# Cross-attention and a quantised feed-forward block: Q and K kept on chip in fp32, four heads at once in 32-row groups

**Profiler page.** How to read it: one execution, slowest core, us unless ns; L and a number is a source line. 1 busy time by engine, 2 the same in 40 slices (tenths; PEclk the granted TensorE clock), 3 DMA queues, 4 the chain that set the end, 5 groups by cost and what they waited for, 6 DMA issues and landing times.

```text
span 202.3 us, 2800 instructions; the slowest of 8 cores (195.0 to 202.3 us)
## 1 busy us (share of the span) xinstructions
PE 151.0 (75%) x1011; PEld 73.8 (36%) x1011; DVE 125.7 (62%) x304; ACT 91.8 (45%) x119; POOL 47.2 (23%) x53
## 2 busy tenths in 40 slices
PE   7076799000899940199994799999999489689794
PEld 2023246000654310034341634443443178245573
DVE  2387378200477991039696179799899528948970
ACT  0033587000529950069996079656599322221230
POOL 6095235000051460000933110200002003002800
PEclk9757999755599995569999799999999958789999
DMA  4988157998441699511000000000000000000000
GB/s 104 238 228 331 18 178 168 192 150 174 139 133 67 123 173 185 143 62 40 0 3 5 6 0 3 0 2 3 0 0 3 5 6 2 26 0 0 28 29 26
DMA packets 7028, 15.14 MB, mean 75 GB/s; under 512 B 968, under 2 KB 4056, under 8 KB 6620
## 3 DMA queue, kind: packets, MB, share of 16 engines
q1 hardware_dynamic: 7004, 14.85, 30.6%
HBM read 11.95 MB, written 2.90 MB: 73 GB/s over the span
## 4 chain that ended last, share of the span: by engine, by line
PE 47%; DMA 18%; SPq 15%; DVE 8%; issue 5%; POOL 3%; ACT 1%; POOLq 0%; DVEq 0%
PE score L877 22%; SPq L256 15%; PE o_ps L877 14%; DMA q_aug<-c_scr 7%; DMA q_scr<-qpart 7%; PE bankC L877 6%; DMA xres<-x 3%; PE bankA L877 3%; DVE xn L595 3%; PE score L1003 1%; POOL wgu_raw L442 1%; POOL wgu_raw L440 1%; DVE stat L651 1%; PE score L890 1%; DVE qsc L551 1%
## 5 line engine op out<-in xcount | busy, mean ns | idle before, releaser
L488 ACT ACTIVATE prob<-score 128x1024 f32<-128x1024 f32 x64 | 65.4, 1024 | 43.6 <-PE score L877 39.8
L877 PE MATMUL score<-q_aug,k_aug 97*128 97x256 bf16 x256 | 41.3, 287 | 27.4 <-DMA q_aug<-c_scr 27.1
L877 PEld LDWEIGHTS score<-q_aug,k_aug 97*128 97x128 bf16 x256 | 20.7, 101 | 57.2 <-DMA q_aug<-c_scr 28.0
L877 PE MATMUL o_ps<-prob,v_aug 128*17 128x256 f32 x512 | 40.7, 392 | 0.1
L877 PE MATMUL score<-cT,wkT 128*128 128x512 f32 x16 | 10.4, 798 | 5.7 <-DMA bk<-b_k 5.7
L877 PEld LDWEIGHTS o_ps<-prob,v_aug 128*17 128x17 f32 x512 | 8.6, 96 | 16.5 <-issue 13.0
L551 DVE TENSOR_REDUCE wsc<-wgu_raw 128x44 f32<-128x704 f32 x4 | 3.4, 881 | 17.4 <-DMA wgu_raw<-w_gate_up 17.4
L718 DVE TENSOR_TENSOR oc<-oT,oden 32x128 f32<-32x128 f32 (+1 forms) x36 | 13.5, 376 | 0.7
L712 DVE STREAM_TRANSPOSE oT<-o_ps 128x256 f32<-128x256 f32 (+1 forms) x9 | 3.7, 413 | 16.3 <-PE o_ps L877 16.2
L405 POOL TENSOR_TENSOR wgu_raw<-wgu_raw,wrs 128x704 f32<-128x704 f32 x4 | 6.0, 1508 | 27.9 <-DVE wrs L679 27.9
L410 POOL TENSOR_TENSOR wgu_raw<-wgu_raw,wsc 128x704 f32<-128x704 f32 x4 | 6.7, 1688 | 24.3 <-DVE wgu_raw L568 24.3
(11 more groups left out here) (186 smaller groups left out, 236.5 us busy)
## 6 DMA issues: line engine op xcount, KB each, us to landing
k_scr<-kpart SPq DMA_DIRECT2D x6, 256.0 KB
k_aug<-k_scr SPq DMA_DIRECT2D x4, 384.0 KB
wgu_raw<-w_gate_up SPq DMA_DIRECT2D x2, 704.0 KB, 20.5
cT<-ctx_t SPq DMA_DIRECT2D x2, 512.0 KB, 9.3
mask_half<-mask SPq DMA_DIRECT2D x1, 1024.0 KB, 10.4
prob<-mask SPq DMA_DIRECT2D x1, 1024.0 KB, 12.2
k_aug<-k_scr SPq DMA_DIRECT2D x4, 256.0 KB
q_scr<-qpart SPq DMA_DIRECT2D x6, 128.0 KB
```

Source lines behind the costliest of these rows:

```text
L488: nc.scalar.activation(prob[:, s % NPROB], score[s % 2][:], ACT.Exp, scale=DK ** -0.5).then_inc(exp_done, 1)
L877: return nc.tensor.matmul(out, lhsT, rhs, start=start, stop=stop)
```

**Starting point.**

| | before |
|---|---|
| time, median of 3 runs | 201.2 us (201.12 to 204.46) |
| span of the profiled execution, slowest core | 202.3 us (cores from 195.0 to 202.3) |
| busy: TensorE / VectorE / ScalarE / GpSimd | 151.0 / 125.7 / 91.8 / 47.2 us |
| last product with V in the loop ends | 159.2 us |
| chain that ended last | TensorE 47%, DMA 18%, SyncE's queue 15%, VectorE 8% |

**Reference program.**

```python
def proj(x, w, b):
    return (x @ w.T + b).reshape(B, -1, H, D_K).transpose(0, 2, 1, 3)
q, k, v = proj(layernorm(x), w_q, b_q), proj(ctx, w_k, b_k), proj(ctx, w_v, b_v)
scores = einsum('bhqd,bhkd->bhqk', q, k) / sqrt(D_K)
scores = where(mask == 0, -1e9, scores)              # the mask given is all ones
x = x + (softmax(scores) @ v) @ w_o.T + b_o
# feed-forward; every operand of a product is rounded to FP4 in blocks of 16
def fp4_quant_dequant(x):
    scale = maximum(max(abs(block)) / 6.0, 1e-12)
    return GRID[searchsorted(MID, abs(block / scale))] * sign(block) * scale
h = layernorm(x)
x = x + fp4_linear(silu(fp4_linear(h, w_gate)) * fp4_linear(h, w_up), w_down)
```

**Modification.**

- Q and K stay in SBUF in fp32 (`kT`, `qf`); no parts, no scratch memory. 32 partitions hold two heads; `parity` makes two copies of Q in which one of the two is zeroed, so a score product reads 32 rows, and four products (four heads) use the four row groups of TensorE.
- A set is four heads, 128 keys and all 512 queries; there are 32 sets. Scores go round a ring of six PSUM banks, two banks to an exponential. One output bank serves all groups; there were two. The softmax shift comes as the bias of the exponential, from one broadcast product.
- V's projection and the second half of Q's and K's run inside the loop. The FP4 rounding of the weights runs on VectorE alone, between the copies of the loop. The mask is looked at on VectorE instead of ScalarE.
- All feed-forward tiles stand behind the loop; VectorE runs them in order. Loads are laid out by the host in the order of the partitions, and some are issued by ScalarE.

```diff
-            def load_rows(g):
-
-                hs, m = slice(GH * g, GH * (g + 1)), g // (G // MT)
-                rows = [sum(PAIRS[:e]) * DK for e in range(NPART + 1)]
-                sp.wait_ge(k_stored[m], 16 * NPART)
-                for e, n in enumerate(PAIRS):
-                    load(k_aug[rows[e]:rows[e + 1], hs, :], k_scr[0:n, :, hs, :].rearrange("e d h n -> (e d) h n"), aug_ready[g])
-                sp.wait_ge(q_stored[m], 16 * NPART)
-                for e, n in enumerate(PAIRS):
-
-                    src = q_scr[e, :, hs, :].rearrange("d h n -> d (h n)").unsqueeze(0).to_broadcast([n, DK, GH * S])
-                    load(q_aug[rows[e]:rows[e + 1], hs, :].rearrange("p h n -> p (h n)"), src, aug_ready[g])
-                sp.wait_ge(c_stored[m], 16)
-                load(q_aug[KROWS:KAUG, hs, :], c_scr[hs].unsqueeze(0), aug_ready[g])
...
+    GH = P // 32
+    G = MT * PAR
+    SETS = G * KT
+    RING = 6
+    NPROB = 3
...
+    F_STEPS = [("op", 0), ("op", 1), ("op", 2), ("op", 3), ("tq", 0)] + gate_up(0) + [("tq", 1)] + gate_up(1) + turned(0) + \
+        [("dn", 0), ("tq", 2)] + gate_up(2) + turned(1) + [("dn", 1), ("tq", 3)] + gate_up(3) + turned(2) + [("dn", 2)] + \
+        turned(3) + [("dn", 3)]
...
+        score = pb("score", [P, RING, S])
+        o_ps, bankM = pb("o_ps", [P, S]), pb("bankM", [P, 512])
...
+            for s in range(2 * SETS):
+                t, p = divmod(s, 2)
+                m, par = divmod(t // KT, PAR)
+                act.wait_ge(qk_done, t + 1)
+                if s % (2 * KT * PAR) == 0:
+                    act.wait_ge(b_ready, m + 1)
+                if t >= NPROB:
+                    act.wait_ge(pv_done, t - NPROB + 1)
+                u = 2 * (s % (RING // 2))
+                nc.scalar.activation(prob[:, t % NPROB, 2 * p:2 * p + 2, :], score[:, u:u + 2, :], ACT.Exp, scale=SCALE,
+                                     bias=bsh[:, m, 2 * p + par:2 * p + par + 1]).then_inc(exp_done, 1)
...
+            def weight(ks):
+                u = ks[0] // 2
+                dve.wait_ge(wgu_loaded[u] if u < 2 else wd_loaded, 16)
+                tiles = []
+                for i, k in enumerate(ks):
+                    b, nb, raw, _ = piece(k)
+                    tiles.append((raw, wsc[:, b:b + nb], wrs[:, b:b + nb], qm[:, i, 0:raw.shape[1]], (1.0 / 6.0, UNTIE)))
+                rounded(tiles, dve_chain)
+                count[0] += len(ks)
+                dve.wait_ge(dve_chain, count[0])
+                for k in ks:
+                    _, _, raw, dst = piece(k)
+                    nc.vector.transpose(dst, raw).then_inc(wgu_ready if k < NWP else wd_ready, 1)
...
+            def parity(m):
+                for par in range(PAR):
+                    nc.vector.tensor_scalar(qz[:, m, par, :], qf[:, m, :], pm[:, par:par + 1], None, ALU.mult).then_inc(qz_ready, 1)
...
+            def keep_k1(n):
+                dve.wait_ge(k1_filled, n + 1)
+                dst, sq = (kT[:, 1, 512 * n:512 * (n + 1)], ksq[:, 1, 512 * n:512 * (n + 1)]) if n < 2 else (qf[:, 1, :], qsq[:, 1, :])
+                b = MT + 1 if n < 2 else 1
+                nc.vector.tensor_scalar(dst, bankM[:], bqk[:, b:b + 1], None, ALU.add).then_inc(k1_kept, 1)
+                dve.wait_ge(k1_kept, n + 1)
+                nc.vector.tensor_tensor(sq, dst, dst, ALU.mult).then_inc(k1_squared, 1)
...
+            scaled(1)
+            dve.wait_ge(xt_filled, 2)
+            nc.vector.tensor_copy(xT[:, 1, :], score[:, 1, :]).then_inc(xt1_kept, 1)
+            peak_of(1, 0, 0, bankM)
+            dve.wait_ge(q_kept, 1)
+            parity(0)
+            peak_of(2, 0, 1, score[:, 3, :])
+            peak_of(3, 0, 2, bankM)
+            spread(0)
+            keep_v(0)
+            shifts(0)
+            keep_v(1)
+            keep_v(2)
+            keep_v(3)
+            keep_v(4)
+            keep_v(5)
+            keep_v(6)
+            keep_v(7)
+            weight((0, 1))
+            o_step(0)
+            keep_k1(0)
+            weight((2, 3))
+            keep_k1(1)
+            keep_k1(2)
+            dve.wait_ge(k1_kept, 3)
+            parity(1)
+            for n, col in ((4, 0), (5, 1), (6, 2)):
+                peak_of(n, 1, col, bankM)
+            spread(1)
+            shifts(1)
+            o_step(1)
+            look(0)
+            look(1)
             flag_inputs()
+            flag_out()
+            weight((4, 5))
             o_step(2)
+            for q0 in range(0, S, 256):
+                o_step(3, q0, q0 + 256)
+            general(flag_of(dve))
+            for t in range(TT):
+                project(t)
+            inputs((0, 1), 2)
+            inputs((2, 3), 2)
+            for t in range(TT):
+                for ch in range(len(CH)):
+                    hidden(t, ch)
+                hidden_quantised(t)
...
+            def qk(t):
+                g, kt = divmod(t, KT)
+                m, par = divmod(g, PAR)
+                if t == 0:
+                    pe.wait_ge(k_kept, 1)
+                    pe.wait_ge(xt0_kept, 1)
+                    pe.wait_ge(xt1_kept, 1)
+                    pe.wait_ge(n_taken, 2)
                 else:
+                    pe.wait_ge(exp_done, 2 * t - 1)
+                if t == 1:
+                    pe.wait_ge(v_taken, 2)
+                if t == 4:
+                    pe.wait_ge(k_kept, 2)
+                if kt == 0:
+                    pe.wait_ge(qz_ready, 2 * m + par + 1)
+                    if m == 1:
+                        pe.wait_ge(k1_kept, 2)
                 for j in range(GH):
+                    rows = slice(32 * j, 32 * j + 32)
+                    ins = mm(score[:, (GH * t + j) % RING, :], kT[rows, m, kt * P:(kt + 1) * P], qz[rows, m, par, :])
                 ins.then_inc(qk_done, 1)
 
+            def pv(t):
+                g, kt = divmod(t, KT)
+                m, par = divmod(g, PAR)
+                if t == 0:
+                    pe.wait_ge(o_zeroed, 1)
+                if g == 0:
+                    pe.wait_ge(v_taken, kt + 1)
+                elif kt == 0:
+                    pe.wait_ge(o_free, g)
+                pe.wait_ge(exp_done, 2 * t + 2)
                 for j in range(GH):
+                    ins = mm(o_ps[32 * j:32 * j + DK + 1, :], v_aug[:, kt, HM * m + PAR * j + par, :], prob[:, t % NPROB, j, :],
                              kt == 0, kt == KT - 1)
                 ins.then_inc(pv_done, 1)
...
+            for t in range(SETS + 1):
+                if t < SETS:
+                    qk(t)
+                if t == 0:
+                    pe.wait_ge(ones_ready, 2)
+                    pe.wait_ge(diag_ready, 1)
+                    mm(bankM[:, 0:HM], ones8[:], diag[:, 0, :]).then_inc(b_filled, 1)
+                    project_v(1)
+                elif t < KT - 1:
+                    project_v(t + 1)
+                elif t in (KT, KT + 2):
+                    if t == KT:
+                        pe.wait_ge(v_taken, KT)
+                    else:
+                        pe.wait_ge(k1_kept, 1)
+                    project_k(bankM[:], 1, (t - KT) // 2).then_inc(k1_filled, 1)
+                elif t == KT + 3:
+                    pe.wait_ge(k1_kept, 2)
+                    project_q(bankM[:], 1).then_inc(k1_filled, 1)
+                elif t in (KT + 4, KT + 5):
+                    n = t - KT - 4
+                    if n == 0:
+                        pe.wait_ge(k1_kept, 3)
+                    else:
+                        pe.wait_ge(n_taken, 4)
+                    pe.wait_ge(k1_squared, n + 1)
+                    norms(bankM, ksq[:, 1, 512 * n:512 * (n + 1)])
+                elif t == KT + 6:
+                    pe.wait_ge(n_taken, 5)
+                    pe.wait_ge(k1_squared, 3)
+                    norms(bankM, qsq[:, 1, :])
+                elif t == KT + 7:
+                    pe.wait_ge(diag_ready, 2)
+                    mm(bankM[:, 0:HM], ones8[:], diag[:, 1, :]).then_inc(b_filled, 1)
+                elif t == 3 * KT - 2:
+                    pe.wait_ge(flagcol_ready, 1)
+                    mm(bankM[0:1, 0:1], flagcol[:], ones[:]).then_inc(fl_filled, 1)
+                if t >= 1:
+                    pv(t - 1)
```

More of the change, by code:

```diff
@@ L33, in build @@
     GUOFF = [0, 512, 1024]
[L34 to L39, removed]
+    CUT = 384
+    PARTS = ((0, CUT), (CUT, I))
     EPS = 1e-5
@@ L109, in build @@
+        kT, qf = sb("kT", [P, MT, S2]), sb("qf", [P, MT, S])
+        qz = sb("qz", [P, MT, PAR, S])
         ksq, qsq = sb("ksq", [P, MT, S2], bf16), sb("qsq", [P, MT, S], bf16)
-        kmax = [sb(f"kmax{m}", [HM, 3]) for m in range(MT)]
-        shift = [sb(f"shift{m}", [HM, S], bf16) for m in range(MT)]
-        q_aug, k_aug = sb("q_aug", [KAUG, H, S], bf16), sb("k_aug", [KAUG, H, S2], bf16)
+        peak, bound, diag = sb("peak", [HM, MT, 3]), sb("bound", [HM, MT]), sb("diag", [HM, MT, HM])
@@ L113, in build @@
+        bsh = sb("bsh", [P, MT, 4])
         v_aug = sb("v_aug", [P, KT, H, DK + 1])
```

(233 more changed lines are left out.)

730 lines of the change are left out of this document (194 added, 536 removed), and 3 rows, old and new, of the table P_STEPS.

**Predicted.** The kernel before was taken as bound by getting split Q and K back from scratch memory. Attention's end, 24 + 67 + 11 + 28 + 6 = 136 us, plus about 71 us gave 207 us, trimmed to 204, range 191 to 219.

**After the run.** Run time went up by 2.9%.

The changed kernel takes 207.4 us (206.95 to 208.5, 4 runs) against 202.0 us before: 2.9% slower, ratio 1.029 with a 95% interval of 1.021 to 1.037. The profiled execution took 207.87 us, its slowest core spans 206.1 us.

The account below looks back on a forecast made before the run.

Parts of the forecast that it names:

- early gain: Score loop: removing the wait for Q and K starts it at 24 us, not 85 us; gain nearly given back.
- three outcomes: Whole kernel against the one before: chances faster 0.31, same 0.28, slower 0.41.
- trim: Whole-kernel sum: cut from 207 to 204 us because stalls in the loop let exponentials run ahead.
- stretch behind the loop: After attention: output projection and moments, input rounding, gating and rounding of four feed-forward tiles, and the end; about 71 us.
- first exponential: Start of the score loop: at 24 us, after loads, LayerNorm, projections and norms in a chain like the present one.
- 32 sets: Score loop: twice the columns of an old step, about 2.1 us each, 67 us in all.
- projections in the loop: Score loop: V, K and Q projections, now inside it, add some 11 us.
- waits for VectorE and half-speed restarts: Score loop: weight rounding ahead of copies stalls it about 7, 11 and 10 us; restarts perhaps 2 us each; 28 + 6.
- Row groups: Score products: four 32-row fp32 groups assumed to overlap; if run one behind another, 3.4 us a set, about 255 us.

**Why the prediction was right, and where it was off.**

**The main cause.** The kernel is 2.9% slower because TensorE waits three times in the loop for VectorE. The change takes the Q and K round trip through HBM out, so the score loop starts at 25.75 us instead of finding its rhythm at 85 us. It gives this gain back at two places. First, VectorE rounds the feed-forward weights alone, and each of three pairs of pieces stands in its program ahead of a copy that TensorE waits for; that costs 24 to 25 us. Second, all four feed-forward tiles stand behind the loop; this stretch went from 43.1 to 67.15 us, and part of that is a move and no loss, since 13.9 us of TensorE's work for two of the tiles lay inside the loop before. That the first is enough to turn the sign is shown: with the same instructions in another order on VectorE the loop took 86.3 instead of 113.2 us and the kernel 180.7 to 183.1 us, 0.898 of the time before (0.888 to 0.908); as the change has it, it is 1.029. Whether putting two tiles back into the loop would turn it as well was not tried. With the rounding left out altogether the ratio was 0.897 (0.880 to 0.915) and the loop again 86.3 us: the place costs, the amount of work does not.

**The forecast** said that the early gain would be nearly given back, 204 us after 201.2, with slower the likeliest of the three outcomes; its sum was 207 us, and the stated 204 us came from a trim. The gain of an early start, the three waits with their places and the long stretch behind the loop were all in the forecast, and all three are in the trace. The terms (the loop is the time from the first exponential to the last product with V, on the profiled core):

| term | forecast | measured | from |
|---|---|---|---|
| first exponential | 24 us | 25.75 us | timeline after |
| 32 sets | 67 us | 76.0 us | 32 x 2.375 us |
| projections in the loop | 11 us | 10.3 us | 86.3 - 76.0, what remains of the loop without the waits |
| waits for VectorE and half-speed restarts | 28 + 6 us | 24.3 us | 113.2 - 86.3 - 2.6 |
| first sets at half clock | none | 2.6 us | 26.21 - 23.65, first to ninth set, with and without half clock |
| stretch behind the loop | 71 us | 67.15 us | windows after |
| sum | 207 us | 206.1 us | span of the profiled execution |

That the sum came within 1 us is luck in part: the sets were put 9 us too short, the waits with their restarts 9.7 us and the stretch behind the loop 3.85 us too long, and these nearly cancel. Two measured terms are remainders, so the measured column adds up by its making.

- **The set** was mis-sized: 2.1 us were taken, a little less than twice a step of the kernel before (0.54 + 0.56 us). The six-bank ring lets the next scores start only behind the first exponential of the set at hand, so 1.19 us of scores and 1.12 us of exponential alternate and ScalarE idles 0.26 us in each set: 2.375 us.
- **The waits** were expected at 7, 11 and 10 us. TensorE's own idle time was 5.0, 6.9 and 7.3 us, 19.2 us in all. One reason is that a pair of pieces took 12.3 to 13.2 us instead of 14; another may be that slower sets bring TensorE later to the wait, which no run isolates. The restarts at half speed and the beat lost around each wait are the other 5.1 us, near the 6 us forecast. That the three waits come from the order of VectorE is shown: they vanish with the order.
- **The trim** is the step that failed. The forecast took 3 us off because exponentials would run ahead during a wait. At the third wait ScalarE did finish two sets whose products with V were still to come, then idled 9.10 us; afterwards the half-speed products with V and scores (1.91 and 2.06 us) had to be made up on TensorE. The next exponential came 8.85 us later than the 2.375-us beat (123.85 instead of 115.00 us), for 7.30 us of idle TensorE: nothing came back. Without the trim the forecast is 207 us, 2.9% above the 201.2 us of before; with it 204 us, 1.4%, and so less of a loss than measured.
- **Row groups.** The forecast assumed that four 32-row fp32 products overlap as four column groups do, and gave 3.4 us a set and 255 us if not; these terms add up to 249 us (207 + 32 x 1.3). With all four in one row group they took 7.12 us at half clock, against 2.06 us in four row groups at half clock, and the kernel 392 us. The assumption held, and its price was set too low because the clock was left out, and the product with V as well: a set took 8.96 us (7.12 + 1.84). The Trainium skill, in "TensorEngine Tiling (Array Packing)", section Key Properties, says that tiles operate independently and can load and multiply in parallel; the two traces agree.
- **Behind the loop** the stretch became 16 us shorter, 51.2 us, with two of the four tiles left out. The other 8 us over the stretch of before were not isolated; in the trace the output projections, the moments of all four tiles and the input rounding stand there before the first gate, where before half of that lay inside the loop.

**What to carry to other kernels.**

Work moved to an engine that is "not the bottleneck" must be read by its place in that engine's in-order program: 12 to 13 us of it ahead of a 0.6-us copy that TensorE waits for cost about 8 us each time, and the same work behind those copies cost nothing here. Before judging a rewrite, sum the loop as a chain (ring of banks, scores, exponential) and list every buffer release that stands behind unrelated work. If such a release exists, reorder first and measure again, since here the order alone separates 3% slower from 10% faster.

**What the runs showed of the hardware.**

- With all score products in one row group TensorE was busy for 100 of 100 us and the granted clock was 0.50, that is 1.2 GHz, for this whole stretch of the loop. In the changed kernel, where the same products use four row groups and TensorE has short gaps (28.99 us busy of 34), it was 1.00, 2.4 GHz. Being busy without a gap did not bring the clock up here. The Trainium skill, in "TensorE: Matmul & The Clock Gate", section "Part 1: The HAM clock gate", says that the throttled state is the default and that a monitor releases it by how busy the engine has been; this stretch does not agree, if busy is what the trace counts as busy. The two programs differ only in the rows that the score products read; why the clock followed them was not tried.
- The first sets of the loop (25 to 32 us) ran at a granted clock of 0.54, 0.76 and 0.65 on three cores of the changed kernel's profiled execution and at 1.00 on the other five, with the same program; on the slowest of them this cost 2.6 us. What decides it was not tried.
- The exponential of 1,024 columns took 1,111 ns with the per-partition bias and 1,024 ns before without one; which of the two changes in its operands (bias, or banks that lie elsewhere) does it was not tried.
- One-operand passes of 704 columns on VectorE took 518 ns after and 807 to 814 ns before, when GpSimd was busy 47.2 instead of 10.5 us; two-operand passes took 880 and 883 ns. The trace of before points at GpSimd: two such passes that began at 64.74 us, while GpSimd worked from 64.90 to 68.12 us, took 2.14 us, and two at 91.48 us, while it stood idle, took 0.92 us. No run isolates it.
